# Edge attributes' low weight part as 64-row matmuls in two row groups, in a graph network kernel

## The diff under test

The high part of the attributes gets a tile of its own, `ea_hi`, which has it in both halves of the partitions. The product with `w1c_lo` takes 64 rows of it per matmul: the blocks f = 0 and 1 use partitions 0 to 63, the blocks 2 and 3 use 64 to 127, and the matmuls for f and f + 2, which stand in different PSUM banks, follow each other. The low weight's product with the attributes' low part is left out. The top half of `ea_st` (the high part) is now written by a ScalarE copy. `z1` waits for both halves of the previous pair's multiply (`s_h1`) before its first matmul, where it waited for one half ahead of f = 0 and for the other ahead of f = 2; it waits for the gathered rows (`s_gb`) only ahead of the first transposes.

```diff
...
         h1_lo = [nc.alloc_sbuf_tensor_at(f"h1_lo{q}", [P, C, GW], F32R,
                                          offset=w3a_lo_at + q * C * GW * 4) for q in range(2)]
         ea_st = [sb(f"ea_st{q}", [P, GW], F32R) for q in range(2)]
+        ea_hi = [sb(f"ea_hi{q}", [P, GW], F32R) for q in range(2)]
         keyhot = [sb(f"keyhot{j}", [P, KEYS], F16) for j in range(4)]
         ea_raw = [sb(f"ea_raw{q}", [P, GW]) for q in range(2)]
         ga = [sb(f"ga{q}", [P, 2, DX]) for q in range(2)]
...
         s_idx = sem("gather_index")
         s_eahi = sem("edge_attr_hi")
         s_east = sem("edge_attr_split")
+        s_eatop = sem("edge_attr_hi_stacked")
         s_pre1 = sem("z1_in_psum")
         s_e1, s_c1, s_q1, s_l1, s_x1 = (sem(f"mish1_{k}") for k in ("exp", "cap", "square", "log", "quotient"))
         s_h1 = sem("h1_chunks")
...
             with sp.Fori(1, (PAIRS - 1) // 2) as m:
                 for c in range(2):
                     sp.wait_ge(s_east, 2 * m + c - 1)
+                    sp.wait_ge(s_eatop, 2 * m + c - 1)
                     load_ea(m, c)
             sp.wait_ge(s_east, PAIRS - 2)
+            sp.wait_ge(s_eatop, PAIRS - 2)
             load_ea((PAIRS - 1) // 2, 0)
...
                 act.wait_ge(s_l2, 2 * m + c + 1)
                 act.activation(r2[c % 2][:], r2[c % 2][:], ACT.Exp, bias=LN2, scale=-1.0).then_inc(s_x2, 1)
-            def step(m, c, first=True, second=True):
+            def ea_top(m, c):
+                q = c % 2
+                act.wait_ge(s_ea[q], 32 * (m + c // 2) + 32)
+                act.activation(ea_st[q][0:DE, :], ea_raw[q][0:DE, :], ACT.Copy).then_inc(s_eatop, 1)
+            def step(m, c, first=True, second=True, ea=True):
                 if first:
                     e1(m, c + 1)
...
                     sq1(m, c + 1)
                     ln1(m, c + 1)
                     x1q(m, c + 1)
+                if first and ea:
+                    ea_top(m, c + 3)
                 if second:
                     sq2(m, c - 1)
                     ln2(m, c - 1)
                     x2q(m, c - 1)
+            ea_top(0, 0)
+            ea_top(0, 1)
             step(0, -1, second=False)
             step(0, 0, second=False)
-            with act.Fori(0, (PAIRS - 3) // 2) as m:
+            with act.Fori(0, (PAIRS - 5) // 2) as m:
                 step(m, 1)
                 step(m, 2)
+            mm = (PAIRS - 5) // 2
+            step(mm, 1)
+            step(mm, 2, ea=False)
             mm = (PAIRS - 3) // 2
-            step(mm, 1)
+            step(mm, 1, ea=False)
             act.wait_ge(s_pre2, 2 * PAIRS)
             step(mm, 2, first=False)
...
                 q = c % 2
                 p = 2 * m + c
                 dve.wait_ge(s_ea[q], 32 * (m + c // 2) + 32)
-                dve.tensor_copy(ea_st[q][:], ea_raw[q][:]).then_inc(s_eahi, 1)
+                dve.tensor_copy(ea_hi[q][:], ea_raw[q][:]).then_inc(s_eahi, 1)
                 dve.wait_ge(s_eahi, p + 1)
-                dve.tensor_tensor(ea_st[q][DE:P, :], ea_raw[q][DE:P, :], ea_st[q][DE:P, :].bitcast(F32),
+                dve.tensor_tensor(ea_st[q][DE:P, :], ea_raw[q][DE:P, :], ea_hi[q][DE:P, :].bitcast(F32),
                                   ALU.subtract).then_inc(s_east, 1)
             def cap1(m, c):
...
                 p = 2 * m + c
                 q = c % 2
                 pe.wait_ge(s_east, p + 1)
-                for j in range(2):
-                    pe.wait_ge(s_gb[q][j], 16 * (m + c // 2) + 16)
-                for f in range(C):
-                    if not first and f % 2 == 0:
-                        pe.wait_ge(s_h1, 2 * p - 1 + f // 2)
-                    cols = slice(f * P, (f + 1) * P)
-                    at = (f % 2) * GW
-                    o = psum[:, f // 2, at:at + GW]
-                    pe.matmul(o, w1c_hi[:, cols], ea_st[q][:], start=True, stop=False)
-                    pe.matmul(o, w1c_lo[:, cols], ea_st[q][:], start=False, stop=False)
-                    for j in range(2):
-                        oj = psum[:, f // 2, at + j * P:at + (j + 1) * P]
-                        mm = pe.matmul(oj, ga[q][:, j, cols], ident[:], is_transpose=True, start=False, stop=j == 1)
+                pe.wait_ge(s_eatop, p + 1)
+                if not first:
+                    pe.wait_ge(s_h1, 2 * p)
+                out = [psum[:, f // 2, (f % 2) * GW:(f % 2 + 1) * GW] for f in range(C)]
+                cols = [slice(f * P, (f + 1) * P) for f in range(C)]
+                for f0 in range(2):
+                    fs = (f0, f0 + 2)
+                    for f in fs:
+                        rows = slice(f // 2 * DE, (f // 2 + 1) * DE)
+                        pe.matmul(out[f], w1c_lo[rows, cols[f]], ea_hi[q][rows, :], start=True, stop=False)
+                    for f in fs:
+                        pe.matmul(out[f], w1c_hi[:, cols[f]], ea_st[q][:], start=False, stop=False)
+                    if f0 == 0:
+                        for j in range(2):
+                            pe.wait_ge(s_gb[q][j], 16 * (m + c // 2) + 16)
+                    for f in fs:
+                        for j in range(2):
+                            mm = pe.matmul(out[f][:, j * P:(j + 1) * P], ga[q][:, j, cols[f]], ident[:],
+                                           is_transpose=True, start=False, stop=j == 1)
                 mm.then_inc(s_pre1, 1)
             def z2(m, c, early=False):
```

## The program it belongs to

```python
mish = lambda x: x * jnp.tanh(jax.nn.softplus(x))
edge_feat = jnp.concatenate([x[src], x[dst], edge_attr], axis=-1)   # 512 + 512 + 64 columns
h = mish(edge_feat @ W1 + b1)
messages = mish(h @ W2 + b2)
agg = jax.ops.segment_sum(messages, dst, num_segments=x.shape[0])
```

## Baseline

| | before |
|---|---|
| time, median of 3 | 1110.73 us (1110.45 to 1114.32) |
| the profiled execution: its own time | 1107.36 us |
| its span | 1105.5 us |
| mean granted TensorE clock | 0.97 of full |
| TensorE busy | 1035.9 us (94%) |
| VectorE busy | 908.1 us (82%) |
| ScalarE busy | 735.9 us (67%) |
| 250 to 500 us (all in the edge stage): TensorE, VectorE, ScalarE busy | 250.00, 240.95, 213.90 us |

### Its profile

One profiled execution on the slowest core, in us unless ns is written; L12 is line 12 of the kernel. 1 busy time (PEld: TensorE's weight loads), 2 busy tenths in 40 slices (PEclk: granted clock), 3 DMA queues, 4 the chain that ended last, 5 costly groups with the idle time before them and its releaser, 6 DMA issues. The chain is left out here.

```text
span 1105.5 us, 19159 instructions
## 1 busy us (share of the span) xinstructions
PE 1035.9 (94%) x6042; PEld 907.0 (82%) x6042; DVE 908.1 (82%) x1634; ACT 735.9 (67%) x818; POOL 569.1 (51%) x409
## 2 busy tenths in 40 slices
PE   5999799999999999999999999999998666998997
PEld 4779688888888888888888888888887555887785
DVE  5442699999999999999999999999999628777355
ACT  1322588888888888888888888888886513452321
POOL 0304666666666666666666666666665046532110
PEclk9999899999999999999999999999999768999998
DMA  8555566666666665666666666666663171311143
GB/s 272 195 181 136 118 137 132 135 135 128 132 134 129 133 135 125 133 131 134 130 135 135 130 131 130 131 133 133 132 128 88 38 176 47 113 58 39 31 136 101
DMA packets 83553, 138.94 MB, mean 126 GB/s; under 512 B 25074, under 2 KB 36034, under 8 KB 83522
## 3 DMA queue, kind: packets, MB, share of 16 engines
q0 software_dynamic: 35392, 88.04, 38.9%
q1 hardware_dynamic: 48130, 50.51, 15.0%
HBM read 122.84 MB, written 15.66 MB: 125 GB/s over the span
## 5 line engine op out<-in xcount | busy, mean ns | idle before, releaser
L573 POOL DMA_INDIRECT ga<-tab_b,idx_ab x158 | 260.3, 1648 | 154.7 <-DMA ga<-tab_a,idx_ab 127.2
L562 POOL DMA_INDIRECT ga<-tab_a,idx_ab x158 | 202.9, 1284 | 164.4 <-issue 90.2
L1463 PE MATMUL psum<-w_hi,h_hi 128*128 128x512 f32 x632 | 255.0, 403 | 0.0
L1463 PE MATMUL psum<-w_lo,h_hi 128*128 128x512 f32 x632 | 248.2, 393 | 0.0
L1484 PEld LDWEIGHTS psum<-onehot,r 128*128 128x128 f32 x1264 | 158.3, 197 | 13.2 <-DVE r L1017 4.3
L1468 PE MATMUL psum<-w_hi,h_lo 128*128 128x512 f32 x632 | 158.7, 394 | 6.5 <-DVE h_lo L1001 6.5
L1484 PE MATMUL psum<-onehot,r 128*128 128x48 f32 x1264 | 153.8, 276 | 6.4 <-DVE aggT L1048 6.4
L711 ACT ACTIVATE r<-psum 128x1024 f32<-128x1024 f32 x79 | 81.2, 1028 | 102.3 <-PE psum L1446 102.3
L1468 PEld LDWEIGHTS psum<-w_hi,h_lo 128*128 128x128 f32 x632 | 119.8, 190 | 32.3 <-DVE h_lo L1001 7.4
L1463 PEld LDWEIGHTS psum<-w_lo,h_hi 128*128 128x128 f32 x632 | 119.4, 189 | 23.5
L1463 PEld LDWEIGHTS psum<-w_hi,h_hi 128*128 128x128 f32 x632 | 119.2, 189 | 23.4
(11 more groups left out here) (137 smaller groups left out, 2072.8 us busy)
## 6 DMA issues: line engine op xcount, KB each, us to landing
ea_raw<-ea_t SPq DMA_DIRECT2D x158, 64.0 KB, 2.9
adj_d<-adjT SPq DMA_DIRECT2D x10, 320.0 KB, 6.0
adj_in<-adj_d SPq DMA_DIRECT2D x10, 320.0 KB, 3.4
xin<-x SPq DMA_DIRECT2D x10, 256.0 KB, 5.1
tab_h<-hout SPq DMA_DIRECT2D x10, 256.0 KB, 4.9
tab_a<-a_sb SPq DMA_DIRECT2D x10, 256.0 KB, 4.4
tab_b<-b_sb SPq DMA_DIRECT2D x10, 256.0 KB, 2.8
xt<-x SPq DMA_DIRECT2D x10, 256.0 KB, 3.1
```

The source lines that it names most:

```text
L562: pool.indirect_dma_start(out=ga[q][:, j, :], out_offset=None, in_=tab_a, in_offset=bass.IndirectOffsetOnAxis(ap=idx_ab[c // 2 % 2][:, q, ...
L573: pool.indirect_dma_start(out=ga[q][:, j, 0:D], out_offset=None, in_=tab_b, in_offset=bass.IndirectOffsetOnAxis(ap=idx_ab[c // 2 % 2][:, q ...
L1463: pe.matmul(o, h1_hi[q][:, k, j * P:(j + 1) * P], part[slot][:, k, :], start=k + i == 0, stop=False)
```

## Forecast, written ahead of the run

The prediction took TensorE and VectorE, tied in a ring and both close to full, to bound the edge stage. It took 3 us off as likeliest, 1110.7 - 3 = 1107.7 us, with a range of 1099 to 1119 us.

## Timing with the edit

Slower: a run takes 3.9% more time than it did.

| | before | changed |
|---|---|---|
| time, median | 1110.59 us (1109.47 to 1114.32, 4 runs) | 1155.09 us (1151.59 to 1156.16, 4 runs) |
| ratio, 95% interval | | 1.0388 [1.0365, 1.0412] |
| profiled execution's span | 1105.5 us | 1154.0 us |
| mean granted TensorE clock | 0.97 | 0.967 |
| 250 to 500 us: TensorE, its weight loads, VectorE busy | 250.00, 220.95, 240.95 us | 250.00, 205.09, 228.00 us |

The mean granted clock is the same, and within 250 to 500 us it is full (1.00) in both, so the clock explains none of the loss. Per pair of tiles the loss is 44.5 / 79 = 0.56 us.

What follows compares the result with a forecast made beforehand.

Steps and rivals of the forecast that it cites:

- TensorE and VectorE are tied in a ring and both nearly full: Edge stage: product, ScalarE's exponential, VectorE's cap, list and multiply out of PSUM, only then the next pair's product.
- Two matmuls hidden are worth at most 0.24 us a pair: Edge product: four low weight matmuls may run two at a time, at 0.12 us each; nothing if weight loads set the pace.
- The array has to empty four times a pair, which with the later start costs 0.15 us a pair: Edge product: nothing runs side by side, array empties between 64-row and 128-row matmuls; 12 us in all, 1122 us.
- the strongest way to the other side: Case for a slower kernel: array emptying plus later start, 1122 us; slower by over 0.5% was given 0.26.
- The wait for both halves of the multiply is 0.05 us, and the shorter product absorbs it: Edge product's start: TensorE arrives about when the multiply's second half ends, 505.41 against 505.36 us, so little wait is likely.
- ScalarE has room for the copy: ScalarE before the exponential: its idle 1.22 us is ample for the added copy of 64x256.
- VectorE would pass on only 0.07 us a pair of a gain: VectorE waited 3.1 us in 42 pairs for the exponential; 6 us over 79 pairs, then its unchanged list is the limit.

## Review

### Why the prediction was wrong

The prediction was 1107.7 us, from 1099 to 1119, with no clear change; the kernel took 1155.09 us against 1110.59, ratio 1.0388 [1.0365, 1.0412]. The main cause: TensorE held back its next weight load at every change between 128-row and 64-row matmuls, of which the change brought four a pair. With the low weight matmuls put back to 128 rows, and all else of the change kept, the kernel took 1116.98 us, 7.7 us above the kernel before and not 44.5. The kernel before, with nothing changed but these matmuls cut to 64 rows, one at a time, took 1216.78 us (one run), 107.5 us above it. The same matmuls as in the change, in an order with one 64-row stretch a pair and not two, took 1126.1 us, 16.9 us above it. That the array runs empty at such a change is an inference: the trace shows only that the next load starts late.

Point by point:

- *TensorE and VectorE are tied in a ring and both nearly full.* This held, and it is why the whole loss reached the end: TensorE's path became the longer one. TensorE's way from the count matmul to the next second product grew from 2.16 to 2.70 us a pair of tiles, 0.54 us, or 43 us over 79 pairs, and VectorE's wait for the exponential grew from 0.07 to 0.65 us a pair.
- *Two matmuls hidden are worth at most 0.24 us a pair.* They did run side by side: two took 0.39 us where one takes 0.38. With all of them in one row group, so that none could be hidden, the kernel took 1169.0 us, 59.8 us above its own runs of the kernel before and not 44.5: 15.3 us more, or 0.19 us a pair. The gain was real, and the weight loads didn't take it away. The Trainium skill, "TensorE: Matmul & The Clock Gate", section "Why this matters for your kernels", has small matmuls in distinct row groups run at the same time, with starts at most 4 ns apart. The trace agrees: the two start 3 to 4 ns apart nearly every time.
- *The array has to empty four times a pair, which with the later start costs 0.15 us a pair.* This is the step that failed. It stood in the prediction as the strongest way to the other side, with a price worked out from no row; the sum behind 1107.7 us had no term for it, and the range ended at 1119 us, below the 1122 us that this way would take even at the prediction's own price. The weight loader idled 0.40 us ahead of the first pair of 64-row loads (0.10 us on average ahead of the product in the kernel before) and 0.17 us ahead of the second, and the 128-row load behind each pair of 64-row matmuls came 0.32 us after the first of their loads where two 128-row loads take 0.22 us. Net of the hidden matmuls TensorE's way grew by 0.54 us a pair, more than three times the price given. A single 64-row matmul among 128-row ones cost 0.34 us. The Trainium skill says it in "TensorEngine Tiling (Array Packing)", section "Key Properties": changing the tiling mode, not just the tile, drains TensorE. The traces agree with it: two 64-row loads into the same rows stood 0.11 us apart, and the load over a change stood 0.31 us behind the one before it.
- *The wait for both halves of the multiply is 0.05 us, and the shorter product absorbs it.* The size was wrong, in a smaller term. In the kernel before, the wait alone, with the old matmuls, gave 1115.13 us against 1108.87, ratio 1.0045: 6.3 us, 0.08 us a pair. The prediction set the multiply's end (505.36 us) against the first matmul (505.41), but what the wait moves is the first weight load, which stood at 505.38, and engines that wait for the multiply go on 0.12 to 0.13 us after its end: VectorE's cast started at 505.49. With the wait alone the first load started together with that cast. In the changed kernel the row change hid this: the load started 0.49 to 0.50 us after the count matmuls whether the multiply had ended 0.17 or 0.29 us after them. So these 6 us don't add to the loss there, but return once the rows are put back. Whether a shorter product would absorb them stays untested, since no run had one.
- *ScalarE has room for the copy.* This held: the copy took 0.40 us and ScalarE still idled 1.42 us ahead of the exponential.
- *VectorE would pass on only 0.07 us a pair of a gain.* No run made TensorE faster, so this stays untested.

### What to carry to other kernels

Count the changes between row sizes in the order in which TensorE runs its matmuls before counting what runs side by side: a lone 64-row matmul of 256 columns among 128-row ones cost 0.34 us more than the 128-row one it replaced, and two pairs of them hidden behind each other gave back about 0.2 us per pair of tiles and cost 0.54 us net of that. Narrow matmuls belong in one long stretch; here even four in one stretch (1126.1 us) stayed behind the 128-row form (1109.24 us), whose other 64 rows add only the low weight's product with the attributes' low part; some 6 us of that distance would be the later wait, an estimate. Where an engine arrives just as a wait ends, moving that wait ahead of earlier matmuls costs time: take the moment when another engine that waits for the same thing goes on (here 0.12 us after the multiply's end), and set it against the weight load, not against the matmul.

### What the runs showed of the hardware

- Going from 128-row to 64-row matmuls, the first load started 0.49 us after two f16 count matmuls of 480 columns began, against 0.20 us for a 128-row load (0.31 us, in the pair shown, where that load also waited for the multiply); behind transposes the loader idled 0.17 us. Going back, the first 128-row load stood 0.31 to 0.32 us behind the 64-row load before it, against 0.11 to 0.14 us between 128-row loads.
- Inside a stretch of 64-row matmuls loading ahead goes on, also into the rows in use: two loads stood 0.11 us apart in one row group, with a matmul under way. Two such matmuls took 0.50 us in one row group and 0.39 us in two, where they started 3 to 4 ns apart.
- Instructions on TensorE's weight loader and on VectorE that waited for the multiply started 0.12 to 0.13 us after its recorded end.
- None of this appears as idle TensorE, whose busy time in 250 to 500 us is 250.00 us in both kernels. It shows in the loader's row (PEld), as idle time with "issue" as releaser, and in the distance of starts. A weight load that waits for a semaphore has the same label (10.9 us in 42 pairs with the later wait alone), so the label doesn't tell the two apart; that the load keeps a fixed distance from the matmuls ahead of it, whenever the multiply ends, does.
